# Linear attention on one core: 64-token score blocks, channel-major weighted sums, one division per four chunks

**Profile.** The page is one execution under the profiler, slowest core; times in us unless marked ns, Lnnn a source line. Parts: engine busy times, 40 slices in busy tenths (PEclk is TensorE's granted clock), DMA queues, the critical chain, the costliest instruction groups (busy, mean ns, idle before and its releaser), DMA issues. The chain is left out here.

```text
span 1276.4 us, 23480 instructions
## 1 busy us (share of the span) xinstructions
PE 1047.1 (82%) x8846; PEld 494.6 (39%) x8846; DVE 653.3 (51%) x2099; ACT 805.9 (63%) x1164; POOL 373.8 (29%) x376
## 2 busy tenths in 40 slices
PE   4479988998999999999879569888888986998930
PEld 2342222322222331222256446544544554665620
DVE  5753656376465340433165146658767774633522
ACT  4437887988899999989735345655444442464520
POOL 2100211211111102333011754134431174355435
PEclk9678998999999999999999889889888897998975
DMA  5170370037047303001012233100000011233422
GB/s 146 46 116 1 59 105 1 2 58 101 6 75 161 89 2 117 18 18 32 10 45 67 85 102 90 48 18 18 16 15 1 1 39 54 82 107 112 131 66 66
DMA packets 83805, 74.23 MB, mean 58 GB/s; under 512 B 11440, under 2 KB 77872, under 8 KB 82800
## 3 DMA queue, kind: packets, MB, share of 16 engines
q1 hardware_dynamic: 73900, 54.93, 19.5%
q0 software_dynamic: 8192, 16.79, 4.3%
q10 hardware_dynamic: 1604, 0.99, 0.3%
HBM read 39.26 MB, written 33.42 MB: 57 GB/s over the span
## 5 line engine op out<-in xcount | busy, mean ns | idle before, releaser
L1282 ACT ACTIVATE attn_probs<-ps 128x1024 f32<-128x1024 f32 x512 | 484.6, 1079 | 54.1 <-PE ps L993 52.6
L1010 PE MATMUL ps<-attn_probs,attn_v 128*18 128x512 f32 x2048 | 270.8, 601 | 6.8 <-DVE room L1241 6.2
L1648 POOL DMA_INDIRECT slots<-moe_xr,moe_slot x128 | 124.7, 974 | 184.2 <-ACT attn_probs L1282 82.8
L993 PE MATMUL ps<-stack 50*128 50x512 bf16 x1024 | 165.9, 388 | 7.2 <-issue 1.2
L1658 POOL DMA_INDIRECT moe_back<-results,moe_slot x128 | 123.4, 964 | 115.2 <-PE ps L1703 45.3
L1713 PE MATMUL ps<-stack,lin_scores 128*128 x312 | 152.9, 613 | 0.0
L1814 ACT ACTIVATE lin_scores<-ps 128x256 f32<-128x256 f32 x156 | 58.5, 381 | 115.1 <-PE ps L1713 114.9
L993 PEld LDWEIGHTS ps<-stack 50*128 50x128 bf16 x1024 | 34.4, 94 | 242.1 <-ACT attn_probs L1282 228.1
L1787 DVE TENSOR_TENSOR lin_scores<-ps,lin_scores 128x256 f32<-128x256 f32 x156 | 59.0, 418 | 104.4 <-ACT lin_scores L1814 104.3
L1739 PE MATMUL ps<-stack,lin_scores 128*128 x624 | 85.2, 280 | 4.8 <-ACT lin_heads_out L1827 4.8
L1739 PEld LDWEIGHTS ps<-stack,lin_scores 128*128 128x128 f32 x624 | 77.6, 195 | 6.5 <-issue 6.5
(11 more groups left out here) (235 smaller groups left out, 1530.5 us busy)
## 6 DMA issues: line engine op xcount, KB each, us to landing
moe_gathered<-slots SPq DMA_DIRECT2D x76, 128.0 KB, 2.3
results<-lin_heads_out SPq DMA_DIRECT2D x76, 128.0 KB
stack<-qk_parts SPq DMA_DIRECT2D x36, 256.0 KB, 9.5
slots<-zeros SPq DMA_DIRECT2D x2, 2496.0 KB, 15.0
qk_parts<-moe_xr SPq DMA_DIRECT2D x32, 128.0 KB, 2.9
qk_parts<-moe_xr SPq DMA_DIRECT2D x16, 192.0 KB, 2.8
stack<-in_expert_w SPq DMA_DIRECT2D x1, 3072.0 KB, 10.4
stack<-qk_parts SPq DMA_DIRECT2D x12, 192.0 KB, 10.5
```

The source lines that it names most:

```text
L993: instruction = T.matmul(k.ps[:, SCORE_BANKS[i % 3][s], :], d.stack[b % 2][rows, 1, pair, kt * P:(kt + 1) * P], d.stack[b % 2][rows, 0, pa ...
L1010: instruction = T.matmul(k.ps[32 * j:32 * j + STRIP, PV_BANK, :], d.v[:, b % 2, kt, first:first + STRIP], d.probs[:, n % A_PROBS, j * BANK ...
L1282: A.activation(d.probs[:, n % A_PROBS, 2 * e * BANK:2 * (e + 1) * BANK], k.ps[:, banks[0]:banks[1] + 1, :].rearrange("p a n -> p (a n)"), ...
L1648: G.indirect_dma_start(out=k.dram["slots"][half], out_offset=bass.IndirectOffsetOnAxis(ap=d.slot[:, s, at, c:c + 1], axis=0), in_=d.xr[:, ...
```

**Timings so far.**

- time, median of 3 (lowest to highest): 1285.47 us (1279.69 to 1287.1)
- profiled execution, own time: 1278.18 us
- profiled execution, span: 1276.4 us
- granted TensorE clock, mean: 0.916 of full speed
- TensorE matmul / weight load busy: 1047.1 us / 494.6 us
- VectorE, ScalarE, GpSimd busy: 653.3, 805.9, 373.8 us
- linear attention: first and last score matmul start: 826.4 us, 1056.7 us

**Computes.**

```python
q = softplus(to_heads(x @ Wq.T + bq)); k = softplus(to_heads(x @ Wk.T + bk)); v = to_heads(x @ Wv.T + bv)
kv = cumsum(k[:, :, :, None] * v[:, :, None, :], axis=1)
k1 = cumsum(k, axis=1)
out = einsum('zsD,zsDe->zse', q, kv) / sum(q * k1, axis=-1, keepdims=True)
return merge_heads(out) @ Wo.T + bo
```

**Modification.** A chunk keeps its 128 tokens, but its scores are made in two halves of 64 tokens: each score block is 64 by 64, so a bank takes 256 columns, with the two halves on different partitions. What the second half gets from the first one goes through the state, which is now kept twice per chunk. The weighted sums are written with all 128 channels along partitions, so that nothing has to be turned; the values lie in a zero-padded tile, so that four heads add into the same 32 partitions, on top of what the state gives. The denominator is made once per group, as a cumulative sum of the keys over up to 512 tokens, multiplied by the queries and summed over each head. One division and one bias per group follow, ahead of the projection. The values' bias moves behind the division, and reading the values out of PSUM moves from VectorE to ScalarE. The buffers for queries, keys and values go from three to two.

```diff
-L_LAG, L_START, NQ, NS, NST = HEAD_GROUPS, 1, 3, 8, 3
+L_LAG, L_START, NQ, NS, NST = HEAD_GROUPS, 5, 2, 7, 3
+SUB = P // 2
+SUB_SCORES = HPG * SUB
+KV_AT, KV = SUB_SCORES, 32
...
+    yield PRODUCT, ("lcum", g)
+    yield PRODUCT, ("lden", g)
...
-def linear_finish(u):
-    g, c = divmod(u, TPG)
-    yield PRODUCT, ("ldiv", u)
-    if c == TPG - 1:
-        yield OTHER, ("rest",)
-        yield PRODUCT, ("lturn", g)
-        yield PRODUCT, ("lproj", g)
+def linear_finish(g):
+    yield OTHER, ("ldiv", g)
+    yield PRODUCT, ("lproj", g)
...
-            for gr in range(HEAD_GROUPS):
-                rows, heads = slice(32 * gr, 32 * (gr + 1)), slice(gr * HPG, (gr + 1) * HPG)
-                instruction = T.matmul(k.ps[rows, bank, 0:HPG * VW], d.k_tok[:, gg % NQ, c, rows],
-                                       d.v[:, gg % NQ, c, heads, :].rearrange("p h c -> p (h c)"), start=True, stop=True)
+            for c in range(TPG):
+                instruction = T.matmul(k.ps[:, bank, c * P:], d.k_tok[:, g % NQ, c, :], d.up_to[:, 0:BANK - c * P],
+                                       start=c == 0, stop=c == TPG - 1)
...
-            if not first:
-                T.wait_ge(k.l_state, states_before(u))
-                T.matmul(k.ps[:, bank, 0:HEADS * VW], d.q[:, gg % NQ, c * P:(c + 1) * P],
-                         d.state[:, u % NST, :, :].rearrange("p h c -> p (h c)"), start=True,
-                         stop=False).then_inc(k.l_inter, 1)
-            T.wait_ge(k.l_sums_out, u + 1)
-            for gr in range(HEAD_GROUPS):
-                instruction = T.matmul(k.ps[:, bank, gr * HPG * VW:(gr + 1) * HPG * VW],
-                                       d.sums[:, u % 2, gr * P:(gr + 1) * P], k.const["head_rows"][:, :],
-                                       start=first, stop=first or gr == HEAD_GROUPS - 1)
+            T.matmul(k.ps[:, bank, :], k.const["one_head"][:, :], d.product[:, :], start=True, stop=True).then_inc(k.full[bank], 1)
...
+        for gr in range(HEAD_GROUPS // 2, HEAD_GROUPS):
+            T.matmul(k.ps[:, gr, 0:SUB_SCORES], d.hide[:, :], d.later[:, :, :].rearrange("p j t -> p (j t)"), start=True,
+                     stop=False)
         for gr in range(HEAD_GROUPS):
             rows = slice(32 * gr, 32 * (gr + 1))
-            T.matmul(k.ps[:, gr, :], d.k[rows, g % NQ, tokens],
-                     d.qz[rows, g % NQ, c, :, :].rearrange("p j t -> p (j t)"), start=not gr % 2,
-                     stop=True).then_inc(k.full[gr], 1)
+            for s in range(2):
+                at = c * P + s * SUB
+                instruction = T.matmul(k.ps[s * SUB:(s + 1) * SUB, gr, 0:SUB_SCORES], d.k[rows, g % NQ, at:at + SUB],
+                                       d.qz[rows, g % NQ, 2 * c + s, :, :].rearrange("p j t -> p (j t)"),
+                                       start=gr < HEAD_GROUPS // 2, stop=True)
...
+    def earlier_tokens(u):
...
+        for s in range(2):
+            for gr in range(HEAD_GROUPS):
...
+                T.matmul(k.ps[rows, L_OUT[s], c * SUB:(c + 1) * SUB], before, d.q[rows, g % NQ, at:at + SUB], start=True,
+                         stop=False)
...
         for j in range(HPG):
-            instruction = T.matmul(out[PAD * j:PAD * j + VW, :], d.v[:, g % NQ, c, gr * HPG + j, :],
-                                   d.scores[:, n % NS, j * P:(j + 1) * P], start=True, stop=True)
+            for gr in range(HEAD_GROUPS):
+                for s in range(2):
+                    rows = slice(s * SUB, (s + 1) * SUB)
+                    instruction = T.matmul(k.ps[32 * gr:32 * (gr + 1), L_OUT[s], c * SUB:(c + 1) * SUB],
+                                           value_columns(d, g, c, gr * HPG + j)[rows, :],
+                                           score_rows(d, u)[rows, gr, j * SUB:(j + 1) * SUB], start=False, stop=j == HPG - 1)
...
+    def state(u):
...
+        for s, tokens in enumerate((slice(0, SUB), slice(0, P))):
+            for gr in range(HEAD_GROUPS):
+                rows, at = slice(32 * gr, 32 * (gr + 1)), KV_AT + s * KV
+                instruction = T.matmul(k.ps[rows, L_OUT[0], at:at + KV], d.k_tok[tokens, g % NQ, c, rows],
+                                       d.v_heads[tokens, g % NQ, c, gr * HPG:(gr + 1) * HPG, :], start=True, stop=True)
...
-            V.tensor_tensor(d.scores[:, m % NS, :].rearrange("p (j t) -> p j t", j=HPG),
-                            k.ps[:, bank, :].rearrange("p (j t) -> p j t", j=HPG), causal,
-                            ALU.mult).then_inc(k.free[bank], 1)
+            V.tensor_tensor(score_rows(d, u)[:, 0:2, :].rearrange("p b (j t) -> p b j t", j=HPG),
+                            k.ps[:, 0:2, 0:SUB_SCORES].rearrange("p b (j t) -> p b j t", j=HPG), causal,
+                            ALU.mult).then_inc(k.l_read[0], 1)
...
-            A.activation(d.sums[:, u % 2, :], k.ps[:, L_OUT[u % 2], :], ACT_FN.Copy).then_inc(k.l_sums_out, 1)
```

More of the change, by code:

```diff
@@ L409, in plan_linear @@
                 preparing = []
-            if not preparing and prepared + 1 < GROUPS and n >= STEPS_PER_GROUP * (prepared - 1) + L_START * HEAD_GROUPS:
+            if not preparing and prepared + 1 < GROUPS and n >= STEPS_PER_GROUP * prepared - L_START:
                 prepared += 1
@@ L415, in plan_linear @@
                 before.append(("lnorm", prepared + 1))
[L416 to L419, removed]
+            if gr == 0:
+                state = ("lstate", g * TPG + c)
         fill(before)
[L421 to L425, removed]
         out = turn_of(works)
         fill(out)
-        if n >= L_LAG and L_STEPS[n - L_LAG][2] == HEAD_GROUPS - 1:
+        if n >= L_LAG and n % HEAD_GROUPS == 0:
             sums = (n - L_LAG) // HEAD_GROUPS
-            works.insert(0, list(linear_finish(sums)))
+            if sums % TPG == TPG - 1:
+                works.insert(0, list(linear_finish(sums // TPG)))
         extra = later.get(n, []) + scatters[:1]
@@ L1902, in sp_loop, with value_columns, score_rows @@
             side(piece)
[L1908 to L1915, removed]
+def value_columns(d, g, c, head):
+    at = (KV - HD) + KV * head - HD * (head % HPG)
+    return d.v[:, g % NQ, c, at:at + KV]
+def score_rows(d, u):
+    at = 2 * (u % (NS // 2))
+    return d.scores[:, at:at + 2, :].rearrange("p b (i n) -> p (b i) n", n=SUB_SCORES)
 def pe_take(T, k, key):
@@ L2001, in take, with scores @@
         return pe_take(T, k, key)
-    def scores(n, g, c):
+    def scores(u):
+        g, c = divmod(u, TPG)
         if c == 0:
@@ L2007, in scores @@
             T.wait_ge(k.l_masked[1], g + 1)
[L2008 to L2013, removed]
+        if u:
+            T.wait_ge(k.l_read[0], u)
+            T.wait_ge(k.l_read[1], u)
+        for gr in range(HEAD_GROUPS // 2, HEAD_GROUPS):
+            T.matmul(k.ps[:, gr, 0:SUB_SCORES], d.hide[:, :], d.later[:, :, :].rearrange("p j t -> p (j t)"), start=True,
+                     stop=False)
@@ new lines, in scores @@
+        instruction.then_inc(k.l_scored, 1)
+    def earlier_tokens(u):
+        g, c = divmod(u, TPG)
+        if c == 0 and g:
+            T.wait_ge(k.l_divided, g)
+        T.wait_ge(k.l_state, u + 1)
+        for s in range(2):
+            at = c * P + s * SUB
+            for gr in range(HEAD_GROUPS):
+                rows = slice(32 * gr, 32 * (gr + 1))
+                if s:
+                    before = d.state[rows, u % NST, 0, :]
+                elif u % TPB:
+                    before = d.state[rows, (u - 1) % NST, 1, :]
+                else:
+                    before = k.zeros[rows, 0:KV]
+                T.matmul(k.ps[rows, L_OUT[s], c * SUB:(c + 1) * SUB], before, d.q[rows, g % NQ, at:at + SUB], start=True,
+                         stop=False)
@@ new lines, in state @@
+    def state(u):
+        g, c = divmod(u, TPG)
+        if c == 0:
+            for key in ("lkt", "lv"):
+                bank, n = k.use[key, g]
+                T.wait_ge(k.free[bank], n + 1)
+        for s, tokens in enumerate((slice(0, SUB), slice(0, P))):
[3 more added lines that the diff above has]
+                                       d.v_heads[tokens, g % NQ, c, gr * HPG:(gr + 1) * HPG, :], start=True, stop=True)
+        instruction.then_inc(k.l_kv, 1)
@@ L2033, in pe_linear @@
     route = pe_route(T, k)
-    T.wait_ge(k.l_zero_out, 1)
-    T.wait_ge(k.l_v_one, 1)
+    for bank in (*range(HEAD_GROUPS), *L_OUT):
+        T.wait_ge(k.free[bank], k.banks.after["loop1"][bank])
     for piece in k.l_first:
@@ L2038, in pe_linear @@
     for n in range(len(L_STEPS) + L_LAG):
-        before, state, after, extra = k.l_plan[n]
+        before, new_state, after, extra = k.l_plan[n]
         for piece in before:
@@ L2042, in pe_linear @@
         if n < len(L_STEPS) and n % HEAD_GROUPS == 0:
-            scores(n, *L_STEPS[n][:2])
-        if state:
-            side(state)
+            scores(n // HEAD_GROUPS)
+        if k.l_sums[n] is not None:
+            earlier_tokens(k.l_sums[n])
```

(124 more changed lines are left out.)

78 lines of the change are left out of this document (28 added, 50 removed).

**After the run.** Slower: a run takes 0.67% more time than it did.

The changed kernel took 1291.27 us in the median (1286.32 to 1297.6, 14 runs) against 1284.29 us for the one before (1276.07 to 1289.15, 14 runs). The ratio is 1.0067, with a 95% interval of 1.0041 to 1.0094: slower, by about 7 us. The forecast was 1273 us, faster; the time lies inside the forecast's range of 1240 to 1312 us, but on the other side of the kernel before.

What follows compares the result with a forecast made beforehand. TensorE was taken to bound linear attention; perhaps 0.2 us less work a chunk, 6 us over 32 chunks, plus 6 us net from waits made 12 us in all, so 1273 us, range 1240 to 1312 us.

Steps and rivals of the forecast that it cites:

- account of TensorE's waits: Linear attention: halved score columns and no copied sums end some TensorE waits, one new wait per group; 6 us net gain.
- The sum of TensorE's work per chunk: Linear attention: 4.8 us after against 4.5 to 5.1 us and the turning before; gain perhaps 0.2 us a chunk.
- hiding and scores: Linear attention, per chunk: hiding with half the columns 0.3 us; scores with half the columns in twice the matmuls 0.6 us.
- Small matmuls at two weight loads: Linear attention, per chunk: 48 matmuls as 96 instructions, weight load 0.030 us each, short streams hidden behind; 2.9 us.
- The rival: Small fp32 matmuls cost 0.10 us each, 48 take 4.9 us; kernel ends near 1335 us; only slower overall given, 0.33.
- Cumulative sum and head sum: Linear attention, per group: four cumulative matmuls and one of 512 columns, 4.4 us at most, taken as 3.9 us.
- TensorE bounds it: Linear attention, about 238 us of the span: TensorE's pieces of a chunk follow each other with no idle time.
- 6 us net: Linear attention: gain from ended TensorE waits for VectorE and ScalarE, counted against the division's new wait per group.
- The wait that was named: Ahead of the projection: the division brings one new wait per group, counted within the 6 us net; no own size.

**Why the prediction was wrong.**

The main cause of the measured outcome: the denominators, made in the new way, cost about 50 us, more than the 43 us that the changed kernel gains on the kernel before when they are left out. Without them it took 1241.3 us instead of 1291.3 us. Two things make up most of the 50 us. One is the reciprocal of 128x512 values on VectorE, 3.36 us for each of eight groups, in a row with TensorE's work: with a copy of 0.69 us in its place, which leaves the division out, the kernel took 1264.5 us, with two reciprocals in a row 1321.2 us. The other is the place of the denominators, behind the preparation of the next group and ahead of the first scores: with them moved six steps into the group's own chunks, and everything computed, the kernel took 1270.5 us; with both edits 1243.7 us. Inside the stage, both edits take 41.8 us off and leaving the denominators out takes 52.1 us off, so about four fifths. Either edit alone is more than the 7 us by which the change lost.

The step of the prediction that failed is its account of TensorE's waits: it let the change end 6 us of them, net, with one new wait per group for the division, and put the reciprocal and the place of the denominators at nothing. The runs showed TensorE's time without work in the stage rising by 33 us, from 35 to 68 us. The waits for the denominators' product and reciprocal, none of them there before, are 31.8 us of the 68 us. The rise is not theirs alone: without denominators TensorE was still without work for 197.0 - 146.5 = 51 us.

Point by point:

- *The sum of TensorE's work per chunk, 4.8 us against 4.5 to 5.1 us.* Right in direction and too careful. By busy time in the stage it is 4.5 us after (hiding 0.48, scores 0.91, small matmuls 2.15, cumulative sum and head sum 0.97) against 5.2 us and 0.2 us for turning the group back. TensorE's busy time fell by 29 us. That 4.8 us came so near is in part luck: hiding and scores were put at 0.3 and 0.6 us, 0.5 us too low together, and the small matmuls 0.75 us too high.
- *Small matmuls at two weight loads of 0.030 us each, 2.9 us per chunk.* Too high by a third: they took 2.15 us. The weighted sums took 0.03 us per matmul, 1.0 us for 32. The rival, in which each costs 0.10 us and the kernel ends near 1335 us, did not happen.
- *Cumulative sum and head sum at 3.9 us per group.* Right: 18.3/7 + 8.9/7 = 3.9 us. The prediction took 3.9 from an upper bound of 4.4 us without a working.
- *"TensorE bounds it".* The prediction read this off rows in which TensorE has no gaps between the pieces of a chunk, and carried it over to the kernel after. Even before, TensorE was without work for 35 of 238 us in the stage; after the change it is for 68 of 242 us, so its lighter work did not shorten the stage.
- *"6 us net" gained from waits, with one new wait per group for the division.* Wrong in sign and size; this is the step that failed. VectorE's masks are halved, but its busy time in the stage stays at 167 us, since the reciprocal takes 26.9 us instead of 8.0 us. The prediction had no term for it: it named the division as a wait and did not price the reciprocal, which comes eight times instead of 32 but over 512 columns instead of 16. The wait that was named, of the projection for the division, came to 3.9 us in the stage (16.0 us in the kernel without denominators); the waits that were not named came to 12.5 us (head sum for product), 19.3 us (next work for the bank that the reciprocal reads) and 17.3 us (turning of the keys for the keys, 8.7 us before).
- *Ahead of the first scores* nothing was expected. 5.1 us were lost there in the profiles, since the first group's denominators stand in front; with them moved away the stretch took 5.6 us instead of 13.0 us. The clearing of the padded values, also new, held up VectorE for 3 us between the attention and the experts, but with it moved the kernel took 1289.5 us, no difference that can be told.

The lower granted clock in the stage, 0.81 against 0.90, is not the cause by itself: without denominators the clock stayed at 0.80 in the stage, and the kernel was 50 us faster all the same; with two reciprocals in a row it was 0.79, and 27 of the 30 us lost were time without work. But it has a part: with the copy in place of the reciprocal the clock was 0.89, and the same matmuls took 158.3 us instead of 174.0 us, 15.7 us of the 29 us by which the stage became shorter. What made the clock differ between these kernels was not tested.

Two things stay open. Beside the denominators the change took the buffers for queries, keys and values from three to two and starts a group's preparation later in the plan; no run takes this back, and the wait for the keys was still 14.2 us without denominators, so that wait may belong to it. And the softmax attention, which is unchanged, ended 4 us later in the profile of the changed kernel than in that of the kernel before; in the profiles of six kernels made from the changed one its last matmuls start at 627.6 us in one and at 631.9 to 633.9 us in five (628.6 us in the kernel before, 632.5 us in the changed one), so it moves by as much without any edit to it.

The Trainium skill, "VectorE: DVE Perf Modes", section "First, the fixed hardware budget", says that the reciprocal is an iterated division which repeats a step eight times. It gives no time; here 512 columns took 3.36 us where a copy from the same bank took 0.69 us, a factor of 4.9, which agrees with a division of several steps and does not show their number.

**What to carry to other kernels.**

Count divisions by the columns that the engine streams: a denominator that is spread over its eight channels before it is inverted fills eight times the columns (here 26.9 us instead of 8.0 us), so price it there (inverting it while it is still one value per head was not tried here), and keep it out of the row that the matrix engine waits in. A sum of an engine's busy time forecasts a change only as long as the engine's time without work stays what it was; when work moves into a chain across three engines, follow the chain and the buffers that its slowest step holds. Work that only the end of a group needs should not stand ahead of what the next group needs first.

**What the runs showed that had not been expected.**

- Matmuls of 64x32 weights on 64 columns ran at about 0.03 us each in a row of 32 (0.99 us), although each stands as two instructions; in the kernel before, four matmuls of 128x9 weights on 128 columns took 0.41 us.
- A reciprocal of 128x512 took 3.36 us and one of 128x16 took 0.25 us; a copy of 128x512 took 0.69 us.
- While GpSimd cleared a tile of 128x4352 in 3.72 us, a VectorE instruction of 0.22 us lasted 3.22 us, until the clearing ended. The Trainium skill, "SBUF — State Buffer", section "Who interferes with whom", says that of a GpSimd instruction and a VectorE instruction in a mode that uses the pair of ports which the two engines share, the first one holds the pair for its whole length and the other is blocked; an instruction of this kind can be in such a mode. This trace agrees, 3.22 us instead of 0.22 us, but does not show the mode.
- A shorter wait of TensorE came with faster matmuls in one run and not in another: with a copy in place of the reciprocal the granted clock in the stage was 0.89, without denominators at all it was 0.80, against 0.81 in the changed kernel. A price taken from two whole times holds both the wait and the clock.
